# A graph network layer that sorts its edges on the chip: two rank ladders advance in one step, and one VectorE reduction reads both PSUM banks

**Profiler page.** One profiled execution on the slowest core, in us unless ns is written; L12 is line 12 of the kernel. 1 busy time (PEld: TensorE's weight loads), 2 busy tenths in 40 slices (PEclk: granted clock), 3 DMA queues, 4 the chain that ended last, 5 costly groups with the idle time before them and its releaser, 6 DMA issues.

```text
span 3040.5 us, 77189 instructions
## 1 busy us (share of the span) xinstructions
PE 2625.7 (86%) x21403; PEld 2064.2 (68%) x21704; DVE 2127.0 (70%) x7338; ACT 1599.4 (53%) x3365; POOL 2011.6 (66%) x2075
## 2 busy tenths in 40 slices
PE   6899999988688888888888888888888888888899
PEld 3555555555577777777777777777777777777776
DVE  8999999997566666666666666666666666666665
ACT  3677777777344444444444444444444444444455
POOL 1254444445677777777777777777777777777772
PEclk7999999999799999999999999999999999999999
DMA  3011111111222222222222222222222222222343
GB/s 94 20 40 27 39 28 39 34 34 31 48 59 59 60 58 58 59 59 60 58 59 59 59 59 58 59 59 59 58 59 59 59 59 58 58 60 55 77 120 103
DMA packets 366054, 171.78 MB, mean 56 GB/s; under 512 B 289494, under 2 KB 330126, under 8 KB 365934
## 3 DMA queue, kind: packets, MB, share of 16 engines
q0 software_dynamic: 69600, 123.49, 16.8%
q1 hardware_dynamic: 274142, 36.29, 7.8%
q10 hardware_dynamic: 22192, 10.53, 1.2%
HBM read 139.11 MB, written 31.04 MB: 56 GB/s over the span
## 4 chain that ended last, share of the span: by engine, by line
PE 79%; issue 12%; DVE 4%; ACT 4%; DMA 1%; POOL 0%; another core or an unknown queue 0%; ACTq 0%; DVEq 0%; SPq 0%; POOLq 0%
PE bk L1209 16%; PE bk L1229 15%; PE bk L1220 14%; PE bk L1207 9%; PE bk L1197 5%; PE bk L1072 4%; PE bk L1106 2%; PE bk L1138 2%; PE bk L1218 2%; PE bk L1060 2%; ACT BIG L1349 2%; PE bk L1240 1%; PE bk L1061 1%; PE bk L1100 1%; PE bk L1275 1%
## 5 line engine op out<-in xcount | busy, mean ns | idle before, releaser
L554 POOL DMA_INDIRECT GA<-q_d,IX x1758 | 1670.8, 950 | 545.2 <-issue 532.9
L921 DVE SCALAR_TENSOR_TENSOR GA<-c_bc,EW,GA 128x128 f32<-128x128 f32 x1758 | 556.8, 347 | 431.9 <-DMA GA<-q_d,IX 429.0
L930 DVE TENSOR_TENSOR BIG<-bk,BIG 128x128 f32 x1758 | 512.3, 291 | 345.2 <-issue 158.2
L1207 PE MATMUL bk<-identf,GA 128*128 128x128 f32 x1758 | 501.1, 285 | 254.2 <-issue 240.1
L1209 PE MATMUL bk<-OHS,P 128*128 128x128 bf16 x5274 | 697.0, 225 | 0.1
L1436 ACT ACTIVATE ED<-bk,eb1c 128x512 f32<-128x512 f32 x440 | 302.2, 687 | 704.3 <-PE bk L1209 688.9
L1209 PEld LDWEIGHTS bk<-OHS,P 128*128 x5274 | 501.6, 96 | 112.0 <-issue 0.2
L1229 PE MATMUL bk<-ED 128*128 128x128 f32 x3516 | 503.0, 286 | 0.0
L519 POOL DMA_INDIRECT rec_d<-BIG,GA x208 | 246.8, 1187 | 375.4 <-issue 285.6
L1220 PEld LDWEIGHTS bk<-W,ED 128*128 128x128 f32 x3516 | 463.5, 192 | 24.1 <-issue 7.6
L1220 PE MATMUL bk<-W,ED 128*128 128x128 f32 x3516 | 464.9, 275 | 12.1 <-issue 0.7
(11 more groups left out here) (247 smaller groups left out, 2639.2 us busy)
## 6 DMA issues: line engine op xcount, KB each, us to landing
GA<-q_d,IX POOLq DMA_INDIRECT x1758, 2.5
q_d<-QS SPq DMA_DIRECT2D x14, 448.0 KB, 3.1
u_d<-QS ACTq DMA_DIRECT2D x98, 64.0 KB
OHS<-u_d SPq DMA_DIRECT2D x18, 256.0 KB, 3.2
rec_d<-ED SPq DMA_DIRECT2D x16, 220.0 KB, 9.7
RW<-rec_d SPq DMA_DIRECT2D x110, 32.0 KB
rec_d<-BIG,GA POOLq DMA_INDIRECT x208
HT<-hT_d ACTq DMA_DIRECT2D x99, 32.0 KB
```

The lines of the kernel that those rows point to most:

```text
L554: e.indirect_dma_start(G[k % 4 * U + u], None, q_d, bass.IndirectOffsetOnAxis(ap=IX[g // BG % 2][:, k * U + u:k * U + u + 1], axis=0))\
L921: ins = e.scalar_tensor_tensor(out=G[k % 4 * U + u], in0=c_bc[:, :], scalar=ew[:, w:w + 1], in1=G[k % 4 * U + u], op0=ALU.mult, op1=ALU.add)
L930: e.tensor_tensor(AGG[:, ds(v, P)], banks[6 + k % 2][:, u * P:(u + 1) * P], AGG[:, ds(v, P)], ALU.add).then_inc(s["ad"], 1)
L1207: e.matmul(z, G[k * U + u], identf[:, :], is_transpose=True, start=True, stop=False)
```

**Old kernel.**

| what | value |
|---|---|
| time, median of 3 runs | 3043.21 us (3039.7 to 3043.89) |
| profiled execution | 3042.35 us, span 3040.5 us |
| PE busy over the span | 2625.7 us (86%) |
| VectorE (DVE) busy | 2127.0 us (70%) |
| ScalarE (ACT) busy | 1599.4 us (53%) |
| GpSimd (POOL) busy | 2011.6 us (66%) |
| sorting stage, 350 to 400 us: DVE, PE, ACT busy | 47.94, 46.34, 37.29 of 50 us |
| edge stage, 850 to 900 us: DVE, PE, ACT busy | 31.69, 43.34, 22.81 of 50 us |
| rank maxima (L746), whole kernel | 416 instructions, 234.6 us, mean 565 ns |

**Task.**

```python
h = jnp.maximum(_layernorm(x, axis=-1), 0.0)
# _L0_gnn_ref(h, row=src, col=dst, dist=edge_weight1, ...)
edge_in = jnp.concatenate([h[row], h[col], dist], axis=1)
e = jax.nn.silu(edge_in @ eW1 + eb1)
e = jax.nn.silu(e @ eW2 + eb2)
agg = jax.ops.segment_sum(e, row, num_segments=h.shape[0])
node_in = jnp.concatenate([h, agg], axis=1)
out = jax.nn.silu(node_in @ nW1 + nb1) @ nW2 + nb2
return x + out
```

**Change tried.** In the even step TensorE now runs the ladder step of both parities, one after the other, and in the odd step none. The two PSUM banks are one tensor of 1,024 columns, the two position tiles one tensor, and one `tensor_reduce` with a further outer dimension writes the maxima of both. So that both parities can write the same column of their position tiles, the odd parity goes through its 16 tiles in a rotated order, beginning with tile 8 (`tile_of`). The semaphore of the maxima counts pairs of steps (`maxima`).

```diff
-        POS = [ga([P, 2 * SC], fp32) for k in range(2)]
+        POSall = ga([P, 4 * SC], fp32)
+        POS = [POSall[:, k * 2 * SC:(k + 1) * 2 * SC] for k in range(2)]
...
-        banks = [ctx.enter_context(nc.psum_tensor(f"bk{i}", [P, 512], fp32)) for i in range(8)]
+        rungs = ctx.enter_context(nc.psum_tensor("bk01", [P, 1024], fp32))
+        banks = [rungs[:, k * 512:(k + 1) * 512] for k in range(2)]
+        banks += [ctx.enter_context(nc.psum_tensor(f"bk{i}", [P, 512], fp32)) for i in range(2, 8)]
...
+        def tile_of(i, u):
+
+            return (u + NU // 2 * (i % 2)) % NU
+
+        def maxima(i, u):
+
+            return (u + i // 2 * NU) + (NU // 2 if i % 2 else 0) + 1
+
         def batch(b):
 
-            return b // 8, b % 8 * 2
+            return b // 8, tile_of(b // 8, b % 8 * 2)
...
-            def ranks(i, u):
-
+            def ranks(pair):
+
+                i, u = pair[-1]
                 e.wait_ge(s["p2"], when[i, u] + 1)
-                e.tensor_reduce(POS[i % 2].rearrange("p (r u) -> p r u", u=NU)[:, :, u],
-                                banks[i % 2][:, 0:4 * NBIN].rearrange("p (b r) -> p r b", r=4),
+                if len(pair) == 2:
+                    assert tile_of(*pair[0]) == tile_of(*pair[1])
+                j0, j1 = pair[0][0] % 2, pair[-1][0] % 2 + 1
+                e.tensor_reduce(POSall[:, :].rearrange("p (j r u) -> p j r u", j=2, u=NU)[:, j0:j1, :, tile_of(i, u)],
+                                rungs[:, :].rearrange("p (j x) -> p j x", j=2)[:, j0:j1, 0:4 * NBIN]
+                                .rearrange("p j (b r) -> p j r b", r=4),
                                 axis=AX.X, op=ALU.max).then_inc(s["tt"], 1)
...
-                    e.wait_ge(s["tt"], when[i, NU - 1] + 1)
+                    e.wait_ge(s["tt"], maxima(i, NU - 1))
...
-                if t < NSLOT and step(t):
-                    ranks(*step(t))
+                if t % 2 == 0 and t < NSLOT:
+                    ranks([p for p in (step(t), step(t + 1)) if p])
...
-                    e.wait_ge(s["tt"], when[(i, u - 1) if u else (i - 2, NU - 1)] + 1)
+                    e.wait_ge(s["tt"], maxima(i, u - 1) if u else maxima(i - 2, NU - 1))
...
-                        e.matmul(z, NMI[:, :], oh[:, u - 1, :], start=False, stop=False, skip_group_check=True)
-                    e.matmul(z, Um[:, :], oh[:, u - 1, :], start=False, stop=False, skip_group_check=True)
-                e.matmul(z, LD[:, min(u, ND - 1), :], oh[:, u, :], start=False, stop=(u == NU - 1), skip_group_check=True)\
+                        e.matmul(z, NMI[:, :], oh[:, tile_of(i, u - 1), :], start=False, stop=False, skip_group_check=True)
+                    e.matmul(z, Um[:, :], oh[:, tile_of(i, u - 1), :], start=False, stop=False, skip_group_check=True)
+                e.matmul(z, LD[:, min(u, ND - 1), :], oh[:, tile_of(i, u), :], start=False, stop=(u == NU - 1), skip_group_check=True)\
                  .then_inc(s["p2"], 1)
...
-                if t < NSLOT and step(t):
-                    ladder(*step(t))
+                if t % 2 == 0 and t < NSLOT:
+                    for p in (step(t), step(t + 1)):
+                        if p:
+                            ladder(*p)
...
-                    e.wait_ge(s["tt"], len(when))
+                    e.wait_ge(s["tt"], NSLOT // 2)
```

**Estimate beforehand.** The prediction took VectorE to set the sorting stage's pace, with TensorE close behind. Of about 30 us saved on VectorE it counted a third as lost to new ladder waits: 3043 - 20 = 3023 us, range 3009 to 3046.

**Outcome.** About level: a run takes 0.13% more time than it did.

The kernel after takes 3045.46 us (median; 3042.13 to 3048.55), the kernel before 3041.57 us in the same comparison: a ratio of 1.0013, 95% interval 1.0008 to 1.0018. It is slower by about 4 us, where 3023 us was forecast. The profiled execution took 3045.24 us, with a span of 3043.4 us against 3040.5 us.

What follows compares the result with a forecast made beforehand.

Steps and rivals of the forecast that it cites:

- hid the double ladder: Sorting stage: a pair of ladders needs 0.7 to 0.85 us, covered by 1,774 ns of other VectorE work, nearly 1 us to spare.
- 145 ns a pair, 30 us in all: Sorting stage, VectorE: one joint reduction of 985 ns replaces two totalling 1,130 ns, over 208 pairs.
- Two thirds of it were to arrive: Sorting stage: a third of the 30 us is lost to new waits for the ladder, leaving 20 us.
- sets the pace: Sorting stage: VectorE sets the pace, TensorE follows closely; a pair takes 3.21 us, VectorE waits only 12.1 us for the ladder.
- TensorE's waits for ScalarE to shrink: Sorting stage: TensorE's 31.0 us of waits for ScalarE's one-hot copies should shrink a little with the double ladder lying there.
- The strongest case against the forecast: Sorting stage: late double ladder idles VectorE 0.2 us more per pair, 42 us against 30, about 3,055 us; slower had chance 0.19.

**Why the prediction was wrong.**

**The main cause.** The kernel after is 3.9 us slower because its first 38 steps, in which the ladders run but no edge is placed yet, take 4.4 us longer with both ladders in one step, while the rest of the sort gains only 2.8 us. With the old order put back in those 38 steps alone, and the double ladder and joint reduction kept everywhere else, the first row of edges was turned into a one-hot at 95.7 us instead of 100.1 us (95.6 us in the kernel before), and the kernel took 3041.54 us against 3041.78 us of the kernel before, ratio 1.0001 (0.9991 to 1.001). The prediction treated these steps like all others. It hid the double ladder, 0.7 to 0.85 us, behind 1,774 ns of other VectorE work in each pair, of which 1,214 ns are the product. In the lead-in there is no product until 94 us (98 us in the kernel after), and where only the build of 0.56 us lay between two reductions VectorE waited about 0.7 us for the ladders.

**The saving was priced by durations, which overlap.** The prediction took 565 ns for each of the two reductions and 985 ns for the joint one, and got 145 ns a pair, 30 us in all. The joint one took 980 ns, so the durations were right. But VectorE starts an instruction about 0.08 us before the one ahead has ended, and a duration counts that overlap once for every instruction. From start to start two reductions are 2 x 0.480 us and the joint one 0.899 us: 0.061 us a pair. The 200 pairs in which both ladders run (the prediction counted 208) make 12.2 us, 11.5 us of it after the lead-in. This was to be read in the trace before, where a reduction started at 504.33 us, lasted 0.56 us, and the next instruction started at 504.81 us. Of some 146 ns that a reduction's duration has beyond its 1.06 ns an element, 61 ns remain from start to start (0.480 us less 396 x 1.058 ns). The Trainium skill says as much in "Perfetto Trace Analysis", section Optimizing Scalar/DVE Operations: the profiled latency is about twice the overhead, because the half for the write's acknowledgement overlaps with the next instruction. The ratio of 146 to 61 ns, 2.4, roughly agrees. The figure that the section gives for reading PSUM, about 125 ns, isn't what remained here; the measurement decides.

**Two thirds of it were to arrive; about two fifths did, and part of that through the clock.** VectorE was 95% busy in the stage and waited little, and the prediction read that as "sets the pace". Added work shows what time is worth there. In the kernel before, 41.6 us of idle memsets on VectorE lengthened the stage by 13.5 us, and 26.6 us of idle matmuls on TensorE by 8.5 us: a third each. 208 idle copies on ScalarE, 30.4 us from start to start, lengthened it by 4.0 us. With the joint reduction split in two again, under the new order of the ladders, the stage took 4.9 us longer, 43% of 11.5 us; about 1.8 us of it lies around stretches in which TensorE's clock had fallen in one trace and not in the other. Neither VectorE nor TensorE sets the pace alone, and time taken from one is mostly handed to waits for the other. There was a sign of it in the kernel before: in the chain of work that ended last, 350 to 700 us, none of the largest groups is VectorE's.

```profile
by line: PE bk L1072 18.8%; PE bk L1106 10.6%; PE bk L1138 8.8%; issue 8.5%; PE bk L1060 7.5%; PE bk L1061 7.0%; ACT BIG L1349 6.4%; PE bk L1100 5.0%; PE bk L1059 3.2%; ACT SQ L1362 2.8%; ACT H L1370 2.8%; ACT BIG L1344 2.2%; PE bk L1085 2.
```

**The double ladder had a price of its own.** The prediction expected VectorE to hide the two ladders with nearly 1 us to spare, and TensorE's waits for ScalarE to shrink. With both ladders in the even step and two separate reductions the stage took 2.1 us more than before, so the order alone costs. The 2.1 us are a sum of two parts. Up to the 379th of the 416 row one-hots, where the first of the two ladders has ended, the order costs 3.9 us (617.4 us after the first one-hot instead of 613.5 us), and with the joint reduction as well the kernel after is only 0.6 us ahead of the kernel before there (612.8 us). In the last steps, where one ladder runs alone and nothing is joined, the new order wins 1.8 us with two reductions and 2.2 us in the kernel after; why wasn't tried. In the kernel after, between 350 and 700 us, VectorE's wait for the ladder rose from 12.1 to 18.3 us, and the wait of TensorE's row match for ScalarE's one-hot from 31.0 to 41.6 us rather than down. The longest of these came where ScalarE works on the node norms: TensorE stood for 2.65 us before 275.8 us, where the kernel before has 1.16 us in its place, and its clock was down for some 3 us from there. The strongest case against the forecast, 0.2 us of new waiting of VectorE in every pair, did not occur: it was 0.06 us. Why the waits for ScalarE grew wasn't tried.

**The lead-in.** Here TensorE has no edges to place, so the loop from ladder to reduction to ladder lies open. Before, one ladder could climb while VectorE reduced the other; now both wait for the same reduction, and a reduction for both. VectorE's waits for the ladder between 70 and 96 us rose from 1.0 to 4.8 us, and with the old order back in the lead-in they were 1.0 us again. One pause also grew: while VectorE waited for the square root of the node norms, TensorE stood for 2.29 us and came back at half clock, with its ladder matmuls 0.33 us apart instead of 0.17 us, until about 91 us. The Trainium skill, in "TensorE: Matmul & The Clock Gate", section What's actually happening, has the same two levels, 1.2 GHz after idling and 2.4 GHz when busy; the trace agrees with 0.33 and 0.17 us for 396 columns. Just before the fall the kernel was already 2.8 us late (the one-hot build of that pair starts at 87.59 us instead of 84.82 us). Idle matmuls put into that pause kept the clock at 1.00 and brought the first row forward by 0.8 us. That is the clock's share of the 4.4 us; for the remaining 3.6 us the shared waits are the explanation, and they are there in the trace with about the right size, but were not changed by themselves.

**The sum, by the profiled executions.** Lead-in +4.4 us, the rest of the sort -2.8 us (about -4.9 for the joining, +2.1 for the order of the ladders), and +1.3 us behind the sort, where nothing was changed and where the kernels of this study lie between 2268.9 and 2274.8 us: +2.9 us of span. The medians give +3.9 us. So the sort itself explains 1.6 us of the 3.9 us; whether the rest is scatter behind the sort or a lasting effect of the new order stays open. The kernel with the old lead-in raises the same question: its sort ends 3.1 us sooner than in the kernel before, its median only 0.2 us. What is shown is that putting back the lead-in takes away the whole loss.

**What to carry to other kernels.**

Price an instruction that is to go by the distance from its start to the next one's start, not by its duration; on small instructions the two differ by more than half of the fixed part. A busy share of 95% doesn't say that an engine sets the pace: here, where two engines hand work to each other, a microsecond of one was worth roughly a quarter to two fifths. And when one loop is made to wait for two things, look at the part of the program with nothing beside the loop, such as its lead-in: the work that is to hide the wait may be missing there, and the old order can be kept.

**What the runs showed of the hardware.**

- One VectorE reduction that read two PSUM banks, 792 elements, kept the rate of a single bank: 980 ns, and from start to start 1.058 ns for each of the 396 elements more, where a reduction of 396 elements in one bank against one of 12 gave 1.06 ns.
- With a pause of TensorE of 2.29 us, and 1.57 us of idle time shortly ahead of it, came half clock for about 3 us; so it was with pauses of 2.65 us (until 275.8 us) and 2.31 us (until 664.0 us) in the kernel after. The same pause of 2.31 us in the kernel with the old lead-in (until 659.7 us) was followed by none: the granted clock stayed at 1.00. So the length of the pause alone did not decide. In the kernel before the longest pause between 70 and 96 us was 1.6 us, and the clock stayed at 1.00.
- With idle memsets added, other VectorE instructions changed their lengths: the one-hot build took 496 ns instead of 560 ns, and a reduction followed by a memset started 0.554 us ahead of it instead of 0.480 us. Why stays open.
